# Second batch's token pieces placed between the first turn's v and score pieces, token rows in a ring of eight

### Which function is being tuned?

```python
h = tok_w[x] + 2.0 * (lora_A[x] @ lora_B)        # 2048 rows of 512, rank 16
n = (h - mean(h)) / sqrt(var(h) + 1e-5)
q, k, v = split(n @ W_qkv.T)                     # per batch, 16 heads of 32
p = softmax(causal(q @ k.T / sqrt(32)))
h = h + (p @ v) @ W_out.T
h = h + ffn(layernorm(h))
```

### What does the change do?

The second batch's token steps are taken out of the front. The first three of them are followed by v's first product, v's second product and v's two transposes; the other eight stand at slots 0, 4, ... 28 before turn 0. The score pieces are spread over slots 0 to 45, where they alternate with tokens, and the next weights move to slots 32 to 38. The ring of embedding rows (`emb`) and of low-rank rows grows from 4 to 8 places and moves out of `probs` into `late`, where the rows of feed-forward weights are placed later (these now wait for the tokens whose rows they replace). `hid` grows from 6 to 8 places. Gathers are issued 5 tokens ahead instead of 4.

```diff
--- before.py
+++ after.py
@@ -151,12 +151,12 @@
     unit_rounded = sb("unit_rounded", [P, 2, 2 * D], BF16)
 
 
-    EMBS, HIDS, LROWS = 4, 6, 4
+
+    EMBS, HIDS, AHEAD = 8, 8, 5
     spare = probs[:, :, :, :].rearrange("p a h c -> p (a h c)")
-    emb = spare[:, 0:EMBS * D].rearrange("p (u n) -> p u n", n=D)
-    hid = spare[:, EMBS * D:(EMBS + HIDS) * D].rearrange("p (u n) -> p u n", n=D)
-    xn = spare[:, (EMBS + HIDS) * D:(EMBS + HIDS + 2) * D].rearrange("p (u n) -> p u n", n=D)
-    lrow = rdenom[:, 2 * P:2 * P + LROWS * RANK].rearrange("p (u n) -> p u n", n=RANK)
+    hid = spare[:, 0:HIDS * D].rearrange("p (u n) -> p u n", n=D)
+    xn = spare[:, HIDS * D:(HIDS + 2) * D].rearrange("p (u n) -> p u n", n=D)
+    lrow = rdenom[:, 2 * P:2 * P + EMBS * RANK].rearrange("p (u n) -> p u n", n=RANK)
     lrowT = rdenom[0:RANK, 0:2 * P].rearrange("p (u n) -> p u n", n=P)
     lb = out_copy[0:RANK, :]
 
@@ -168,6 +168,7 @@
     ROWS = 3
     unit_rows = late[:, 0:ROWS * WIDE].rearrange("p (u n) -> p u n", n=WIDE)
     unit_grid = late[:, ROWS * WIDE:(ROWS + 1) * WIDE]
+    emb = late[:, 0:EMBS * D].rearrange("p (u n) -> p u n", n=D)
     unit_stage = w_rows[:, 3, :].bitcast(BF16)
 
     scoresT = [ps(f"scoresT{u}", [P, 2, C]) for u in range(2)]
@@ -303,36 +304,49 @@
 
     ORDER = [[[] for _ in range(NS * SLOTS + 1)] for _ in range(TURNS + 1)]
 
-    def token_steps(begin, end):
-
-        for m in range(begin, end + 3):
-            if m == begin:
-                yield from ((None, "la", m), (None, "la", m + 1), (None, "lm", m))
-            if m + 2 < end:
-                yield None, "la", m + 2
-            if m + 1 < end:
-                yield None, "lm", m + 1
-            if begin <= m - 2 < end:
-                yield None, "tt", m - 2
-            if m < end:
-                yield None, "th", m
-                if m + EMBS < NT:
-                    yield None, "tg", m + EMBS
-            if begin <= m - 1 < end:
-                yield None, "tn", m - 1
-            if begin <= m - 3 < end and m - 3 < QT:
-                yield None, "tl", m - 3
+    def token_step(m, begin, end):
+
+        pieces = []
+        if m == begin:
+            pieces += ["la", m], ["la", m + 1], ["lm", m]
+        if m + 2 < end:
+            pieces.append(["la", m + 2])
+        if m + 1 < end:
+            pieces.append(["lm", m + 1])
+        if begin <= m - 2 < end:
+            pieces.append(["tt", m - 2])
+        if m < end:
+            pieces.append(["th", m])
+            if m + AHEAD < NT:
+                pieces.append(["tg", m + AHEAD])
+        if begin <= m - 1 < end:
+            pieces.append(["tn", m - 1])
+        if begin <= m - 3 < end and m - 3 < QT:
+            pieces.append(["tl", m - 3])
+        return [(None, kind, c) for kind, c in pieces]
+
 
     front = ORDER[0][-1]
     front += [(0, "w", c) for c in range(KC)]
-    front += list(token_steps(0, QT))
+    for m in range(QT + 3):
+        front += token_step(m, 0, QT)
     front += [(0, kind, c) for kind in "kq" for c in range(NC)]
-    front += list(token_steps(QT, NT))
+    for m in range(3):
+        front += token_step(QT + m, QT, NT)
+        front += ([(0, "v", 0)], [(0, "v", 1)], [(0, "vt", 0), (0, "vt", 1)])[m]
+    for m in range(3, QT + 3):
+        ORDER[0][4 * (m - 3)] += token_step(QT + m, QT, NT)
+    for c in range(KC):
+        ORDER[0][32 + 2 * c].append((1, "w", c))
+    for n in range(NSC):
+        ORDER[0][n * (NS * SLOTS - 2) // NSC].append((0, "s", n))
 
     def plan_half(i):
 
         half, ahead = ORDER[i + 1], i + 1
-        if ahead < TURNS:
+        if ahead == 0:
+            ORDER[1][-1] += [(0, "m", a) for a in range(2)]
+        elif ahead < TURNS:
             if i >= 0:
                 half[-1] = [(ahead, "k", 0)] + half[-1] + [(ahead, "k", c) for c in range(1, NC)]
                 for slot, c in zip(Q_SLOTS, range(NC)):
@@ -555,7 +569,7 @@
         def gather_token(m):
             if m >= EMBS:
                 pool.wait_ge(h_made, m - EMBS + 1)
-                pool.wait_ge(l_turned, m - LROWS + 1)
+                pool.wait_ge(l_turned, m - EMBS + 1)
             for rows, table in ((lrow, lora_a), (emb, tok_w)):
                 pool.indirect_dma_start(
                     out=rows[:, m % EMBS, :], out_offset=None, in_=table,
@@ -577,7 +591,9 @@
             _, n, _ = UNITS[k]
             if k == 0:
                 pool.wait_ge(didx_in, 16)
-            if k >= ROWS:
+            if k < ROWS:
+                pool.wait_ge(h_made, NT - EMBS + 2 * k + 2)
+            else:
                 pool.wait_ge(unit_rounded_made, k - ROWS + 1)
             for y, table in enumerate((w_gate, w_up)):
                 pool.indirect_dma_start(
@@ -621,7 +637,7 @@
         pool.affine_select(out=identf[:, :], in_=identf[:, :], compare_op=ALU.not_equal, fill=1.0,
                            base=0, pattern=[[-1, P]], channel_multiplier=1).then_inc(ident_made, 1)
         pool.wait_ge(ids_in, 16)
-        for m in range(EMBS):
+        for m in range(AHEAD):
             gather_token(m)
         pool.wait_ge(ident_made, 2)
         pool.tensor_copy(identb[:, :], identf[:, :]).then_inc(ident_made, 1)
@@ -652,7 +668,7 @@
                 pe.wait_ge(emb_in[m % EMBS], m // EMBS * 32 + 32)
                 if m >= 1:
                     pe.wait_ge(l_copied, m)
-                pe.transpose(lturned, lrow[:, m % LROWS, :], identf[:, :]).then_inc(l_turned, 1)
+                pe.transpose(lturned, lrow[:, m % EMBS, :], identf[:, :]).then_inc(l_turned, 1)
             elif kind == "lm":
                 pe.wait_ge(l_copied, m + 1)
                 if m >= 2:
```

### What did one profiled run look like?

How to read it: one execution, slowest core, us unless ns; L and a number is a source line. 1 busy time by engine, 2 the same in 40 slices (tenths; PEclk the granted TensorE clock), 3 DMA queues, 4 the chain that set the end, 5 groups by cost and what they waited for, 6 DMA issues and landing times. The chain is left out here.

```text
span 931.4 us, 11724 instructions
## 1 busy us (share of the span) xinstructions
PE 768.7 (83%) x4182; PEld 447.5 (48%) x4197; DVE 657.1 (71%) x971; ACT 436.2 (47%) x607; POOL 472.9 (51%) x356
## 2 busy tenths in 40 slices
PE   4879988889799599899799799988647998889764
PEld 1444656456356356546556456554213554445431
DVE  5734755865785884784784684684827999999993
ACT  1212106516534743643733543645415767776752
POOL 6745014575494394493494393590102365556532
PEclk9985679899799799899899899898878999999996
DMA  7464306317225413513514414361011112210000
GB/s 218 138 157 153 122 19 157 122 45 170 90 69 131 131 55 82 168 43 89 162 43 98 130 55 123 90 224 59 12 56 46 44 48 69 68 47 23 12 30 27
DMA packets 51505, 84.46 MB, mean 91 GB/s; under 512 B 20813, under 2 KB 29799, under 8 KB 50295
## 3 DMA queue, kind: packets, MB, share of 16 engines
q1 hardware_dynamic: 28727, 52.77, 18.9%
q0 software_dynamic: 6624, 18.49, 7.8%
q10 hardware_dynamic: 16096, 12.45, 4.6%
HBM read 36.48 MB, written 21.77 MB: 63 GB/s over the span
## 5 line engine op out<-in xcount | busy, mean ns | idle before, releaser
L400 POOL TENSOR_TENSOR attn_probs<-attn_probs 128x2048 f32<-128x2048 f32 (+3 forms) x70 | 231.6, 3309 | 117.9 <-ACT attn_probs L966 97.7
L1097 DVE TENSOR_REDUCE attn_part_max<-attn_work 128x1 f32<-128x512 f32 (+3 forms) x384 | 192.3, 546 | 49.3 <-PE attn_work L723 30.8
L966 ACT ACTIVATE attn_probs<-attn_scoresT 128x1024 f32<-128x1024 f32 (+1 forms) x192 | 151.5, 809 | 122.4 <-PE attn_scoresT L807 69.5
L723 PE MATMUL attn_work<-attn_k_stack,attn_q_stack 96*128 96x512 f32 (+3 forms) x384 | 145.7, 443 | 21.7 <-DVE attn_part_max L1097 12.0
L698 PE MATMUL attn_work<-xT,attn_w 128*128 128x512 f32 x576 | 148.4, 408 | 8.3 <-DVE attn_qk L1067 8.3
L804 PE MATMUL attn_scoresT<-attn_q_stack,attn_k_stack 98*128 98x512 f32 (+3 forms) x384 | 129.1, 413 | 11.1 <-ACT attn_probs L966 6.5
L698 PEld LDWEIGHTS attn_work<-xT,attn_w 128*128 128x128 f32 x576 | 107.7, 193 | 39.8 <-DVE attn_qk L1067 10.2
L723 PEld LDWEIGHTS attn_work<-attn_k_stack,attn_q_stack 96*128 96x128 f32 x384 | 77.9, 212 | 81.5 <-issue 31.9
L1467 PE MATMUL feed_gu<-xT,feed_xT 128*128 128x352 bf16 x512 | 84.1, 319 | 25.0 <-DVE feed_gu_sb L1369 25.0
L804 PEld LDWEIGHTS attn_scoresT<-attn_q_stack,attn_k_stack 98*128 98x128 f32 x384 | 75.6, 207 | 31.7 <-ACT attn_probs L966 14.6
L1067 DVE TENSOR_TENSOR attn_qk<-attn_work,attn_qk 128x512 fp32r<-128x512 f32 x32 | 22.1, 691 | 96.5 <-ACT attn_qk L870 96.5
(11 more groups left out here) (120 smaller groups left out, 1162.4 us busy)
## 6 DMA issues: line engine op xcount, KB each, us to landing
attn_q_stack<-attn_qk SPq DMA_DIRECT2D x96, 128.0 KB
attn_k_stack<-attn_qk POOLq DMA_DIRECT2D x64, 128.0 KB, 4.7
w_scratch<-attn_w SPq DMA_DIRECT2D x4, 1536.0 KB, 6.2
attn_w<-w_scratch SPq DMA_DIRECT2D x4, 1536.0 KB, 8.3
h_scratch<-attn_probs SPq DMA_DIRECT2D x16, 256.0 KB, 2.3
attn_k_stack<-attn_qk SPq DMA_DIRECT2D x32, 128.0 KB, 4.1
attnT_scratch<-attn_out_copy SPq DMA_DIRECT2D x16, 256.0 KB, 2.4
out_dram<-feed_y SPq DMA_DIRECT2D x16, 256.0 KB, 2.0
```

Of the source, the lines that this page charges most:

```text
L400: eng.tensor_tensor(sums_at(s), sums_at(s), probs[:, PROBS_SLOT[s], :, 0:nq], ALU.add).then_inc(probs_added, 1)
L723: mm = pe.matmul(bank[:, 0:nk], q_stack[u][0:3 * HD, h, t * P:(t + 1) * P], k_stack[u][0:3 * HD, h, k0:k0 + nk], start=True, stop=not diag ...
L966: act.activation(probs[:, PROBS_SLOT[s], hp * 2:hp * 2 + 2, 0:nq], scoresT[hp][:, :, 0:nq], ACT.Exp, scale=SM_SCALE).then_inc(probs_made, 1)
L1097: dve.tensor_reduce(part_max[:, k0 // C, h, t:t + 1], work[u][:, 0:nk], AX_X, ALU.max, negate=True).then_inc(work_free[u], 1)
```

### How fast was the old version?

| | before |
|---|---|
| median of 3 runs | 935.14 us |
| profiled execution | 933.17 us |
| its span | 931.4 us |
| TensorE (PE) busy | 768.7 us, 83% |
| VectorE (DVE) busy | 657.1 us, 71% |
| ScalarE (ACT) busy | 436.2 us, 47% |
| GpSimd (POOL) busy | 472.9 us, 51% |

### Did it help?

Change in run time: -1.3%.

| | before | after |
|---|---|---|
| median | 935.26 us (4 runs, 933.4 to 936.82) | 922.77 us (4 runs, 921.95 to 923.82) |
| ratio to before | 1 | 0.9868, 95% interval 0.9847 to 0.9889 |
| profiled execution, its span | 933.17, 931.4 us | 923.82, 922.0 us |
| second batch's first token piece to last score piece, TensorE | 68.3 us | 56.3 us |
| first row maxima of turn 0 ready for the next step | 127.12 us | 116.01 us |

The account below looks back on a forecast made before the run. TensorE's fixed order before the first attention turn was taken to bound the kernel: 3.5 + 1 = 4.5 us, less about 1.5 of new waits = 3, plus 2 from the clock, total about 5, giving 930.5 us, range 925 to 935.5.

Parts of the forecast that it names:

- the first and third together: Before the first attention turn: idle time and closer pieces, forecast without the clock as 4.5 us less about 1.5, 3 us.
- The pieces of TensorE fill nearly all of this stretch, and what it saves comes off the end: Before the first attention turn, TensorE's work stays and fills nearly everything; only idle time, largest piece 5.15 us, can be won.
- One for one: Every us saved before the first attention turn's last score maximum was to shorten the whole kernel by as much.
- v's copy on ScalarE waits for the stacks of q and k, so some 4 us of the stall stay: Second batch's early tokens: v's copy waits for the stacks, next token's copy behind it; some 4 of 5.15 us stay.
- new waits on the banks: Before the first attention turn: new waits for the three banks were to cost about 1.5 us.
- 1.5 us of small gaps: Between the second batch's tokens: small gaps of 1.5 us fill with scores, entered in the sum as 1 us.
- The clock gives 2 us: v's products among tokens keep the clock high, halving token work for some 4 us: 2 us gained; scores stay at 0.50.
- The row is issued one token earlier, ahead of the copies: At the 5.15 us gather stall, the longer ring issues the token's row before the copies of q and k into stacks.
- The other side: v's copy holds ScalarE, tokens and VectorE beyond the old stall; v's clock gain before scores is lost: about 938 us, slower 0.11.

### Why was the prediction wrong?

**The main cause of the 12.5 us.** v's two products and its transposes, some 8 us of TensorE's work, now run among the first token pieces of the second batch, where they lengthen nothing: they fill time in which TensorE waited for a gather (5.15 us in one place), and they keep its clock up for the tokens behind them. With v's place changed alone the kernel took 927.3 us (8.2 us off 935.5), and the token stretch with v in it took 31.2 us against 31.75 without. With that and the ring of eight it took 922.6 us. With two spare products there and v left where it was it took 937.4 us, 1.9 more than before, though the token stretch wasn't longer with 7.6 us of extra products in it (31.1 us): it is v's work being gone from its old place that makes the kernel faster. With v put last and all the rest of the change kept, 928.4 us.

Of the 12.0 us by which the traced stretch from the second batch's first token piece to the last score piece is shorter, 5.0 are TensorE's idle time, about 4 its clock, and about 3 the closer succession of its pieces (the end of one overlaps the start of the next). The prediction had 3 us for the first and third together and 2 for the clock. Both terms were too small, the first by more.

**"The pieces of TensorE fill nearly all of this stretch, and what it saves comes off the end": right in place.** Of the gain 11.1 us are there at turn 0's first row maxima (127.12 us before, 116.01 after). "One for one" held only roughly in the traces: the rest of the execution took 806.0 us after and 804.3 before.

VectorE in the kernel before, then in the one after:

```profile
127.12 0.19 DVE L1104 TENSOR_TENSOR attn_neg_max<-attn_part_max 128x32 f32<-128x32 f32 x1
```

```profile
116.01 0.19 DVE L1120 TENSOR_TENSOR attn_neg_max<-attn_part_max 128x32 f32<-128x32 f32 x1
```

**"v's copy on ScalarE waits for the stacks of q and k, so some 4 us of the stall stay": this step failed.** It put the copy's wait in the place of the gather's without a row for when the stacks land. And it had the wait itself wrong. The copy waits for the stacks of k alone, as the kernel after has it:

```python
            elif kind == "v":
                act.wait_ge(work_made, n + 1)
                if c == 0:
                    for k in (1, 2):
                        act.wait_ge(stack_in[i % 2][k], stacked(i, k))
```

In `stack_in`, 1 and 2 are the two parts of k's stack and 0 is q's. In the trace after, the DMAs for k's stack were issued by 58.8 us and took at most 6.7 us to land, so they were in by 65.5 us; those for q's were issued until 68.2 us. ScalarE in the trace after, v's two copies being L898:

```profile
66.97 0.60 ACT L898 ACTIVATE attn_qk<-attn_work 128x512 f32<-128x512 f32 x1 [5.33 <-PE attn_work L714]
67.46 0.25 ACT L909 ACTIVATE attn_rdenom<-attn_outT 16x128 f32<-16x128 f32 x1
71.12 0.60 ACT L898 ACTIVATE attn_qk<-attn_work 128x512 f32<-128x512 f32 x1 [3.41 <-PE attn_work L714]
```

Each copy starts as its product ends: TensorE released it, not the stacks. In the run with v among the tokens and the scores behind them it started at 65.67 us, so k's stacks were in by then. Nothing of the stall stayed. The idle time of TensorE fell by 5.0 us and its pieces overlap by 3 us more, where the prediction had 4.5 less 1.5 for new waits on the banks. Those waits did come, 0.96 and 1.06 us for the score maxima beside smaller ones, and are in the 5.0. The prediction's own sum has a slip here too: it speaks of 1.5 us of small gaps and adds up 1.

**"The clock gives 2 us": the mechanism was right and its size was missed, about 4 us net.** The prediction took a gain over some 4 us of tokens. The granted clock, in windows of the trace after (it is the third number from the end; 1.00 is 2.4 GHz and 0.50 is 1.2 GHz):

```profile
62.00:64.00 2.00, 2.00 (x6) 1.39 (x6) 1.93 (x4) 0.00 (x0) 0.84 (x3) 0.75 1.00 240
64.00:66.00 2.00, 2.00 (x6) 1.55 (x5) 0.85 (x3) 0.00 (x0) 1.70 (x2) 0.50 0.82 171
66.00:68.00 2.00, 2.00 (x6) 0.79 (x5) 0.00 (x0) 0.74 (x2) 1.72 (x4) 0.90 0.87 202
68.00:70.00 2.00, 2.00 (x10) 1.63 (x10) 1.80 (x4) 0.00 (x0) 1.43 (x3) 1.00 0.99 297
...
78.00:80.00 2.00, 1.27 (x10) 0.97 (x9) 1.93 (x5) 0.60 (x1) 0.40 (x1) 1.00 0.29 114
80.00:82.00 2.00, 1.77 (x3) 0.82 (x4) 2.00 (x5) 0.27 (x1) 0.57 (x2) 0.51 0.05 17
```

It fell to 1.2 GHz in v's first product (4.61 us for 12 matmuls, where the second took 3.06), came back to 2.4 GHz before 68 us and stayed until 80: nine us behind the end of v's second product at 71.1, not four. Before the change it fell at about 61 us, in the pair of low-rank products that took 1.40 us, and stayed down until v's products at about 92 us. Where exactly it falls differs from trace to trace: with the ring alone, v not among the tokens either, it was at 63 us. The low-rank products of the eight tokens (TensorE's busy time is the first number behind the comma), before and after:

```profile
57.81:126.12 68.31, 14.95 (x16) 3.57 (x16) 0.60 0.45 135
```

```profile
58.73:115.00 56.27, 10.87 (x16) 2.75 (x16) 0.66 0.46 136
```

With their transposes the tokens' matmuls took 20.6 us where they took 26.4, a gain of 5.9. Against it stand v's products (4.61 + 3.06 us where they took 6.85) and the next weights' transposes (3.55 us where they took 2.02), which now run in part or wholly at the low clock; the scores took 24.93 us in both. That leaves about 4 us.

The Trainium skill says on the page "TensorE: Matmul & The Clock Gate", in its part on the clock gate, that "the default state is throttled, and activity releases the throttle"; the trace of the kernel before agrees as to dense products, 0.50 up to v's and 1.00 from some 2 us into them. The trace also shows a stretch where TensorE was hardly ever idle and the clock stayed low: from 70 to 90 us of the kernel before it was busy 18.8 of 20 us, with transposes and products of 16 rows, at 0.50 throughout.

**"The row is issued one token earlier, ahead of the copies": right, and worth less than it looked.** With the ring alone the kernel took 931.3 us; the wait came one token later and was 3.10 us instead of 5.15. With v among the tokens the first use of these rows comes later in any case, and in the whole change a ring of four was as good (923.0 us). Gathers of token rows took 3.4 us to land in the first batch and 4.8 us beside the stack copies, by the profile's medians in windows of the kernel before. The Trainium skill, on the page "DMA: Bandwidth & Descriptors", under queues and completion order, says that each engine takes the queues with work in turn, a packet at a time; that the gathers are late but not shut out agrees with these two numbers, though no run here isolates it.

**Scores in turn with tokens.** The prediction gave 1 us to small gaps that scores fill. On top of v's place and the ring it is worth nothing that was measured (922.6 without, 922.8 with). With a ring of four or with v last there are waits to fill, and there the kernels with it were 4.3 us faster (927.3 to 923.0) and 2.8 us (931.3 to 928.4). Neither pair differs in this alone: in both the next weights move too, in the first the ring of `hid` grows to eight, and in the second v goes behind the scores. The ring and the order of the scores each bring the 4 to 5 us that v's place alone leaves, and the second of them adds nothing. Why the two don't add was read from single traces only: with v's place alone TensorE waits 0.70 and 0.78 us for gathers, its clock falls during token 13's product instead of behind token 14's, and v's first product took 4.60 us against 3.06. How much of this belongs to the ring, and how much to where the clock's fall happened to lie in the one execution seen, stays open.

**The other side.** The prediction's case for a slower kernel had two parts. v's copy was to hold up ScalarE: it held nothing up. v's clock gain before the scores was to be lost: it was, at a cost of 0.8 us in v's products and 1.5 in the next weights' transposes, and the 5.9 us gained in the tokens outweigh it.

### What carries over to other kernels?

Where an engine alternates between thin work that waits and dense work that doesn't, put the dense work into the waits of the thin: here 7.6 us of it left a stretch of 31 us no longer, paid by 3.2 us less idle time and by 5.1 us that TensorE's clock took off the thin work. It pays only if the dense work is then gone elsewhere: with spare products the kernel was 1.9 us slower. A clock gain is sized over the whole stretch, from the time at the high clock before and after (here 13.7 and 18.0 us), as the moved work and its old neighbours can lose what the thin work gains. A fall in busy time is not yet the clock's, since closer pieces overlap more. And a wait that one expects to take another's place wants its own row, with the time at which what it waits for was there.

### What did the runs show of the hardware?

TensorE's high clock outlasted v's dense products by 9 us of thin tokens and scores in the whole change (71.1 to 80 us), and by 8 us in the run with v among the tokens and the scores behind them (69.8 to 77.5 us). Its fall inside v's first product shows that it can fall in the midst of dense work too: of the five traces that have v or spare products in this place, four show the first of them at about 4.6 us and one at 3.06. It also rose without v's or spare products near: for some 3 us (93.7 to 97 us) among scores and transposes of tokens with the ring of four in the whole change, and for 3 us behind the twelve transposes of the next weights with the scores behind the tokens. So v's products are not all that can bring it up.

The clock that the profile gives for the first 45 us can't be relied on: its value there doesn't fit the durations. In the trace after, the window and two rows within it:

```profile
30.00:40.00 10.00, 10.00 (x23) 4.31 (x23) 8.21 (x16) 2.08 (x5) 8.21 (x13) 1.00 0.52 161
```

```profile
31.22 2.07 PE L676 MATMUL attn_scoresT<-attn_out_copy,attn_rdenom 16*128 16x512 f32 x2
33.22 1.11 PE L684 MATMUL attn_scoresT<-identf,attn_probs 128*128 128x128 f32 x4
```

It says 1.00, but the pair of products takes 2.07 us as it does at 0.50 (81.16 us), not 1.12 as at 1.00 (61.27 us). By their own durations the first batch's tokens ran at the low clock as well.
